# Moved scratch, spread hooks, fewer ones-matmuls, bank-wise waits and early quarters in a fused memory-attention and gated MLP kernel

**Profile.** How to read it: one execution, slowest core, us unless ns; L and a number is a source line. 1 busy time by engine, 2 the same in 40 slices (tenths; PEclk the granted TensorE clock), 3 DMA queues, 4 the chain that set the end, 5 groups by cost and what they waited for, 6 DMA issues and landing times.

```text
span 3027.7 us, 40426 instructions; the slowest of 8 cores (2992.1 to 3027.7 us)
## 1 busy us (share of the span) xinstructions
PE 2921.8 (97%) x13504; PEld 1323.4 (44%) x13504; DVE 1797.9 (59%) x2573; ACT 910.3 (30%) x1220; POOL 254.6 (8%) x480
## 2 busy tenths in 40 slices
PE   8899999999999999989999999999999999998999
PEld 3354444444444444434444444444444444443444
DVE  7465055776776776854544777767645556347336
ACT  3364432112234341233433334423333202110110
POOL 1000000000000000100000000000000000001000
PEclk9999999999999999989999999999999999999999
DMA  9678588887977779867877777786679989869855
GB/s 217 143 150 193 145 157 186 173 167 136 204 156 147 151 149 207 209 120 160 180 163 145 146 147 149 150 198 149 126 162 202 240 197 218 178 153 213 178 108 122
DMA packets 234889, 506.62 MB, mean 167 GB/s; under 512 B 17216, under 2 KB 114624, under 8 KB 230592
## 3 DMA queue, kind: packets, MB, share of 16 engines
q0 software_dynamic: 68544, 241.20, 50.4%
q1 hardware_dynamic: 156928, 210.40, 22.1%
q10 hardware_dynamic: 9216, 52.43, 5.5%
HBM read 616.17 MB, written 122.68 MB: 244 GB/s over the span
## 4 chain that ended last, share of the span: by engine, by line
PE 76%; DMA 10%; DVE 7%; issue 3%; ACT 2%; SPq 1%; ACTq 0%; DVEq 0%; POOL 0%; POOLq 0%
PE ps L1055 60%; PE ps L986 9%; PE ps L1012 5%; DMA ta<-spill_d 2%; DVE ta L1701 2%; DMA spill_d<-stg 2%; DMA res_d<-att 1%; DMA wr<-w_t 1%; DMA ta<-ctxt_d 1%; ACT att L1239 1%; DMA att<-trig_d 1%; DMA att<-ctx_d 1%; DVE att L1640 1%; DVE att L1637 1%; ACT sc L1254 1%
## 5 line engine op out<-in xcount | busy, mean ns | idle before, releaser
L1055 PE MATMUL ps<-ta,wr 128*128 128x512 bf16 x10304 | 2244.0, 380 | 45.2 <-DVE ta L1701 15.8
L1055 PEld LDWEIGHTS ps<-ta,wr 128*128 128x128 bf16 x10304 | 1006.8, 98 | 1275.9 <-issue 75.9
L986 PE MATMUL ps<-wr 128*128 128x512 bf16 x2048 | 455.4, 384 | 28.4 <-DVE ta L1680 26.0
L986 PEld LDWEIGHTS ps<-wr 128*128 128x128 bf16 x2048 | 201.6, 99 | 279.5 <-issue 49.3
L1320 ACT ACTIVATE stg<-ps,cst 128x512 bf16<-128x512 f32 x168 | 114.6, 687 | 534.7 <-DVE ps L1824 279.3
L883 POOL DMA_DIRECT2D wr<-h_t x256 | 135.5, 530 | 1452.2 <-PE ps L1055 1215.9
L1788 DVE TENSOR_TENSOR sc<-ps,sc 128x512 f32<-128x512 f32 x96 | 66.3, 690 | 280.1 <-PE ps L1055 255.6
L1680 DVE SCALAR_TENSOR_TENSOR ta<-ps,cst,sc 128x512 bf16<-128x512 f32 x128 | 92.5, 748 | 191.8 <-ACT sc L1254 118.1
L1310 ACT ACTIVATE sc<-ps 128x512 f32<-128x512 f32 x96 | 56.8, 591 | 446.6 <-PE ps L1055 446.6
L1832 DVE TENSOR_TENSOR ps<-ps,sc 128x512 f32<-128x512 f32 x96 | 66.9, 697 | 205.6 <-PE ps L1055 205.4
L1012 PE MATMUL ps<-wr 128*128 128x512 bf16 x768 | 166.1, 379 | 2.4 <-DVE ta L1680 2.4
(11 more groups left out here) (149 smaller groups left out, 1735.8 us busy)
## 6 DMA issues: line engine op xcount, KB each, us to landing
wr<-h_t POOLq DMA_DIRECT2D x256, 512.0 KB, 8.9
wr<-w_t POOLq DMA_DIRECT2D x96, 512.0 KB, 9.0
spill_d<-stg SPq DMA_DIRECT2D x68, 512.0 KB, 11.8
wr<-fw_t POOLq DMA_DIRECT2D x64, 512.0 KB, 7.9
ta<-spill_d ACTq DMA_DIRECT2D x32, 896.0 KB, 13.5
ctx_d<-att SPq DMA_DIRECT2D x32, 512.0 KB, 8.6
att<-ctx_d SPq DMA_DIRECT2D x32, 512.0 KB, 11.8
ctxt_d<-att SPq DMA_DIRECT2D x32, 512.0 KB, 7.9
```

What stands on the lines that cost most here:

```text
L986: ins = tensor.matmul(psum[2 * q + which][:, 0:C], ring_w(item, 8 * which + k), xn_mov(s, k, half), start=(k == 0), stop=(k == 7))
L1055: ins = tensor.matmul(psum[bank][:, 0:C], ring_w(item, k), ta(slot, k), start=(start and i == 0), stop=(i == nk - 1), skip_group_check=not ...
```

**Old kernel.**

| what | value |
|---|---|
| median of 3 runs | 3263.69 us |
| lowest and highest run | 3024.59 us, 3469.43 us |
| the profiled execution, its own time | 3029.28 us |
| its span, slowest core (core 7) | 3027.7 us |
| spans of the 8 cores | 2992.1 to 3027.7 us |
| TensorE (PE) busy | 2921.8 us, 97% |
| weight loads (PEld) | 1323.4 us, 44% |
| VectorE (DVE) busy | 1797.9 us, 59% |
| ScalarE (ACT) busy | 910.3 us, 30% |
| GpSimd (POOL) busy | 254.6 us, 8% |
| share of the chain that ended last: PE, DMA, DVE | 76%, 10%, 7% |
| HBM traffic | 244 GB/s |

**Task.**

```python
xn = layernorm(x)                                     # 1024 features
# attention branch
magnitude = sigmoid(xn @ W_mag.T + b_mag) * 5.0
phi = random_phases * position * 0.01
mem_r = cumsum(magnitude * xn * cos(phi)); mem_i = cumsum(magnitude * xn * sin(phi))
acc_mag = cumsum(magnitude)
mr, mi = mem_r / sqrt(acc_mag + 1e-8), mem_i / sqrt(acc_mag + 1e-8)
phi_q = phi + xn @ W_q.T + b_q
context = concat([xn * cos(phi), xn * sin(phi),
                  mr * cos(phi_q) + mi * sin(phi_q), mi * cos(phi_q) - mr * sin(phi_q)])   # 4096
h = gelu((layernorm(context) * ln_g + ln_b) @ W1.T + b1)   # W1: 2048 x 4096
attn = xn + h @ W2.T + b2
# feed-forward branch, hidden size 4096
f = silu(xn @ w1 * s1) * (xn @ w2 * s2)
f = gelu(f @ h1 * h1_s); f = gelu(f @ h2 * h2_s); f = f @ w3 * s3
return x + attn + f
```

**Modification.**

1. The scratch of the angle tables (`tr_p`, `tr_e`, `tr_cs`) lies in operand slots 3 and 1 of `TA` instead of `ATT`, and the waits on the residual stores `st_res` and on the table stores `st_trig` move with it.
2. The first steps of half 0's recurrence that fall in the second gated stage are in hooks 1, 3, 5, 7, and then in every hook from 9; before they were in seven of each eight hooks.
3. VectorE adds the three squares, and the ones-matmuls of `mid_sum` are two instead of four.
4. TensorE waits for each PSUM bank before its first use in a stage (`bank_left`), not for all at the stage's start. 64 matmuls of 128 columns run ahead of the first layer norm sum, and the fourth `ln` comes after two groups of the gated stage.
5. The quarters of half 1's context (`EARLY`, loaded for `w1` of half 1) are loaded in `seven_t` at the end of `w1` of half 0, behind the product that leaves them, and no longer in the first unit of `w2` of half 0. The last `c21` and `c12` of a stage before a reload are done by VectorE in the next stage. The four result blocks `seven_w2` of half 0 are stored with two transfers.

```diff
@@ -261,7 +261,7 @@
 _free = {0: _h[28:30] + hooks_of(("h2", 0))[2:-2] + hooks_of(("w3", 0))[2:]
-         + [h for i, h in enumerate(hooks_of(("fw", 1))) if i % 8 != 7],
+         + hooks_of(("fw", 1))[1:9:2] + hooks_of(("fw", 1))[9:],
@@ -517,13 +518,16 @@
     def tr_p(b):
-        return 4096 + C * (b % 2)
+        o = (3 * 16 + 8) * 256 + C * (b % 2)
+        return TAF[:, o:o + C]
...
-        return 5120 + C * (b % 2)
-
-    def tr_cs(b):
-        return 6144 + C * (b % 2)
+        o = (3 * 16 + 12) * 256 + C * (b % 2)
+        return TAF[:, o:o + C]
+
+    def tr_cs(b, first, n):
+        o = (1 * 16 + 12 + 2 * (b % 2)) * C + first
+        return TA[:, o:o + n]
@@ -712,7 +716,7 @@
                     sync.dma_start(out=ap(trig_d, i * 128 * 2 * C, [[2 * C, 128], [1, 2 * C]]),
-                                   in_=ab(tr_cs(i), 2 * C)
+                                   in_=tr_cs(i, 0, 2 * C)
@@ -828,9 +832,17 @@
         def seven_w2(s):
-            for e in r_order(N_OUT[s[0]]):
-                sync.wait_ge(v_r, R_IDX[s, e] + 1)
-                sync.dma_start(out=blk_dram(y_fm, *r_block(s, e)), in_=part(s, e)).then_inc(st_y, 16)
+            if s[1] == 0:
+
+                sync.wait_ge(v_r, R0[s] + 16)
+                landed_b(sync, next_seven(s), "B21", 1)
+                for c in range(2):
+                    sync.dma_start(out=ap(y_fm, c * 8 * 128 * C, [[C, 128], [128 * C, 8], [1, C]]),
+                                   in_=ap(ATT, c * 8 * C, [[ATTP, 128], [C, 8], [1, C]])).then_inc(st_y, 16)
+            else:
+                for e in r_order(N_OUT[s[0]]):
+                    sync.wait_ge(v_r, R_IDX[s, e] + 1)
+                    sync.dma_start(out=blk_dram(y_fm, *r_block(s, e)), in_=part(s, e)).then_inc(st_y, 16)
@@ -942,15 +954,14 @@
             tensor.wait_ge(v_sum, n + 1)
-            tensor.wait_ge(a_sqm, n + 1)
+            tensor.wait_ge(v_sq, n + 1)
...
-            tensor.matmul(psum[7][:, 0:C], ONES, ab(M_SQX), start=(b == 0), stop=False)
-            tensor.matmul(psum[7][:, 0:C], ONES, ab(M_SQM), start=False, stop=False)
-            tensor.matmul(psum[7][:, 0:C], ONES, ab(M_SQM + 256), start=False, stop=(b == 7)).then_inc(p_sum, 1)
+            tensor.matmul(psum[7][:, 0:C], ONES, ab(M_SQX), start=(b == 0), stop=(b == 7)
+                          ).then_inc(p_sum, 1)
@@ -960,6 +971,11 @@
                         mid_sum(step[1])
+
+        def bank_left(bank):
+
+            if bank in bank_free:
+                tensor.wait_ge(*bank_free.pop(bank))
@@ -972,9 +988,10 @@
                 elif t:
-                    for sm, v in bank_free.values():
-                        tensor.wait_ge(sm, v)
-                    bank_free.clear()
+                    bank_left(2 * q)
+                    bank_left(2 * q + 1)
+                if t == 0 and i == 1:
+                    ln(3)
@@ -988,22 +1005,21 @@
                     hook(s, i // 4, (i // 2) % 2)
-            for b in range(6):
-                bank_free["fw", b % 2] = ((a_silu, v_fw)[b % 2], 64 * t + 64)
+            for i in range(61, 64):
+                bank_free[2 * (i % 3)] = (a_silu, 64 * t + i + 1)
+                bank_free[2 * (i % 3) + 1] = (v_fw, 64 * t + i + 1)
...
-            chained = STAGES[STAGES.index(s) - 1][0] in ("sig", "proj")
-            if not chained:
-                for sm, v in bank_free.values():
-                    tensor.wait_ge(sm, v)
-                bank_free.clear()
-            for i in range(16 if kind == "sig" else 32):
+            n = 16 if kind == "sig" else 32
+            for i in range(n):
...
-                if i >= 6 or chained:
+                if i >= 6:
                     tensor.wait_ge(a_fill, f0 + i - 5)
+                else:
+                    bank_left((f0 + i) % 6)
@@ -1012,7 +1028,8 @@
                 ins.then_inc(p_fill, 1)
-            bank_free["fill"] = (a_fill, f0 + (16 if kind == "sig" else 32))
+            for i in range(n - 6, n):
+                bank_free[(f0 + i) % 6] = (a_fill, f0 + i + 1)
@@ -1058,6 +1075,7 @@
             def m1(u):
+                bank_left(banks(u)[0])
@@ -1066,6 +1084,7 @@
             def m6(u):
+                bank_left(banks(u)[1])
@@ -1074,6 +1093,7 @@
             def m5(u):
+                bank_left(banks(u)[2])
@@ -1128,10 +1145,14 @@
             if right_after(s) is not None and right_after(s)[0] not in N_OUT:
-                bank_free["r"] = (v_r, R0[s] + 4 * n)
+                for w in (u - 1, u):
+                    for bank, block in zip(banks(w), ("c11", "c21", "c12")):
+                        bank_free[bank] = (v_r, R_OUT[w, block] + 1)
...
-        for k in range(4):
+        for i in range(64):
+            tensor.matmul(psum[0][:, 0:128], ONES, ONES, start=(i == 0), stop=(i == 63))
+        for k in range(3):
@@ -1152,7 +1173,7 @@
             if k == 4:
-                scalar.wait_ge(a_trig, 8)
+                scalar.wait_ge(st_res, 64)
@@ -1187,10 +1208,10 @@
                         scalar.wait_ge(st_trig[par], 16 * (i // 2))
-                    n = tick(scalar.activation(out=aw(tr_p(i)), in_=aw(tr_e(i)), func=AF.Abs))
-                    scalar.activation(out=ab(tr_cs(i) + 256), in_=aw(tr_e(i)), func=AF.Sin, scale=-TWO_PI)
+                    n = tick(scalar.activation(out=tr_p(i), in_=tr_e(i), func=AF.Abs))
+                    scalar.activation(out=tr_cs(i, C, C), in_=tr_e(i), func=AF.Sin, scale=-TWO_PI)
                     scalar.wait_ge(a_tick, n)
-                    scalar.activation(out=ab(tr_cs(i)), in_=aw(tr_p(i)), func=AF.Sin, bias=vec("hpi"),
+                    scalar.activation(out=tr_cs(i, 0, C), in_=tr_p(i), func=AF.Sin, bias=vec("hpi"),
@@ -1263,7 +1284,9 @@
             if EARLY[nxt] and p == 0:
-                scalar.wait_ge(p_m["m3"], U0[s])
+
+                left_by = {"B11": "m1", "B22": "m4", "B12": "m7", "B21": "m2"}[quarter]
+                scalar.wait_ge(p_m[left_by], U0[s])
@@ -1377,7 +1400,18 @@
             c21(o - 1)
+            after = next_seven(s)
+            after = next_seven(after) if after else None
+            ahead = after is not None and EARLY.get(after, False)
+            if ahead:
+                for par in range(4):
+                    scalar.wait_ge(st_n[par], 16 * 4 * (after[1] + 1))
+                load_b(next_seven(s), "B11", 0)
+                load_b(next_seven(s), "B21", 0)
+                load_b(next_seven(s), "B12", 0)
             c21(o)
+            if ahead:
+                load_b(next_seven(s), "B22", 0)
@@ -1386,12 +1420,9 @@
                 copy_m1(U0[s] + o)
-                if reload and o == 0 and EARLY[nxt] or reload and o == n - 1 and not EARLY[nxt]:
+                if reload and o == n - 1 and not EARLY[nxt]:
...
-                if reload and o == 0 and EARLY[nxt]:
-                    for quarter in ("B11", "B22", "B12", "B21"):
-                        load_b(s, quarter, 0)
@@ -1448,10 +1479,7 @@
             after(shifted[k])
-            if k == 4:
-                vector.wait_ge(st_trig[0], 64)
-                vector.wait_ge(st_trig[1], 64)
-            elif 4 < k < 12:
+            if 4 < k < 12:
@@ -1486,10 +1514,9 @@
         def trig(b):
-            p, e = aw(tr_p(b)), aw(tr_e(b))
+            p, e = tr_p(b), tr_e(b)
...
-                vector.wait_ge(st_res, 64)
@@ -1617,6 +1644,10 @@
             vector.tensor_tensor(out=ab(M_SUM), in0=t1, in1=t2, op=ALU.add).then_inc(v_sum, 1)
+            vector.wait_ge(a_sqm, n + 1)
+            n1 = tick(vector.tensor_tensor(out=ab(M_SQX), in0=ab(M_SQX), in1=ab(M_SQM), op=ALU.add))
+            after(n1)
+            vector.tensor_tensor(out=ab(M_SQX), in0=ab(M_SQX), in1=ab(M_SQM + 256), op=ALU.add).then_inc(v_sq, 1)
@@ -1682,6 +1713,12 @@
                     vector.wait_ge(v_fw, f + 1)
+                    if t == 0 and j == 8:
+
+                        vector.wait_ge(a_trig, 8)
+                    if t == 0 and j == 12:
+                        vector.wait_ge(st_trig[0], 64)
+                        vector.wait_ge(st_trig[1], 64)
@@ -1795,8 +1832,9 @@
-            def out_r(u, which, src):
-
+            def out_r(u, which, src, s=s):
+
+                name, n = s[0], N_OUT[s[0]]
@@ -1818,21 +1856,21 @@
-            def c21(u):
+            def c21(u, s=s):
...
-                if rkind:
+                if s[0] not in T_KIND:
                     vector.wait_ge(v_c21, u + 1)
-                    out_r(u, "c21", bank)
-
-            def c12(u):
+                    out_r(u, "c21", bank, s)
+
+            def c12(u, s=s):
...
-                if rkind:
+                if s[0] not in T_KIND:
                     vector.wait_ge(v_c12, u + 1)
-                    out_r(u, "c12", bank)
+                    out_r(u, "c12", bank, s)
@@ -1854,6 +1892,9 @@
                 u2(u)
+                if o == 0 and came and came[0] not in T_KIND:
+                    c21(u - 1, came)
+                    c12(u - 1, came)
@@ -1901,7 +1942,7 @@
```

(7 more changed lines are left out.)

**Effect.** The kernel now needs 0.81% less time.

The changed kernel took 2997.95 us (median of 4 runs, 2996.36 to 2999.8). The kernel before took 3020.45 and 3024.59 us beside it: the ratio is 0.9919 with a 95% interval of [0.9895, 0.9943], 0.8% faster, about 24 us. Beside the experiments the kernel before took 3021.15 to 3029.75 us in eight more runs, so 24 us is uncertain by a few us.

The account below looks back on a forecast made before the run. The prediction took the kernel as bound by TensorE, 2921.8 of 3027.7 us busy. Its terms, 13 + 15 + 7 + 9 + 3 = 47 us off executions like the profiled 3029.3 us, gave 2980 us, range 2955 to 3025.

Parts of the forecast that it names:

- First gated stage: TensorE's 10.9 us wait for scratch sharing memory with residual stores, plus 2.7 us of clock, both go: 13 us.
- the moved scratch removes the stall: In the first gated stage, moving the angle tables' scratch removes TensorE's standstill until 98 us and the low clock after it.
- Second gated stage: Giving the recurrence's tail room in every other hook saves 9 us of waits and 6 us of clock; normalisation waits stay.
- The clock term: In the second gated stage, 60 us at 0.91 and 100 us at 0.95 cost about 10 us; 6 us counted.
- Squares: Two of four 512-column matmuls per sum go, 32 in all at 0.216 us each: 6.9 us.
- VectorE's adds lie off the path: VectorE's two adds for each sum, replacing matmuls on the squares, were claimed to cost TensorE nothing.
- Early quarters: TensorE idles 11.2 of 70 us at clock 0.95; loads and sums ahead give 7 us and 2 us of clock.
- loads and sums ahead close the gap: For the early quarters, doing loads and sums ahead was to give 7 us of TensorE's 11.2 us idle time.
- Waits per bank and warm-up: Waiting for each PSUM bank separately and the early warm-up together give 3 us.
- The way to the other side: Loads and waits before evictions hold TensorE at stage ends; six 15 us gaps with their clock make 3070 us; slower: 0.06.

**Why the prediction was wrong in its size.**

It forecast 47 us less, 2980 us. The kernel gained 24 us. The direction was right and three of the five terms were about right in size; of the two largest, one was a third of what it was to be and the other was not there. So steps of the mechanism failed, named below, and not only the number.

**The main cause of the measured outcome.** TensorE has less to do and waits less. The largest single part is the squares: 64 ones-matmuls of 512 columns less. With them back alone the kernel took 3005.8 us instead of 2998.0, and its stages (from the first weight load of one to that of the next, mean of the eight cores) 9.8 us more. Next is the part on the early quarters, by its fewer and later stores: with that whole part undone the kernel took 3006.1 us, and `w2` of half 0 and `w1` of half 1 took 6.2 us more. By the times of the whole kernel the two parts weigh alike (7.8 and 8.2 us more); that the squares are the larger one is read from the stages. The first gated stage gave 4.8 us in the profiled execution (250.5 to 245.8), and 3.6 us against the mean of the eight kernels that have this stage alike (246.9, with a scatter of 2.8). The waits per bank gave about 3 us: `sig` of half 1 went from 29.2 to 27.6 us and `proj` of half 1 from 56.7 to 55.3 us in every kernel that has them. That part was not undone by itself. The page shows it in the idle time of the projections' matmuls, before and after:

```profile
L1012 PE MATMUL ps<-wr 128*128 128x512 bf16 x768 | 166.1, 379 | 2.4 <-DVE ta L1680 2.4
...
L1028 PE MATMUL ps<-wr 128*128 128x512 bf16 x768 | 166.1, 379 | 0.0
```

**First gated stage, forecast 13 us, measured 4.8.** The step that failed was that the moved scratch removes the stall. It removed one wait (10.9 us in the mean of the cores) and uncovered the next (5.0 us). The chain of work in the changed kernel, core 5 (start, us, what), shows both:

```profile
66.08 2.30 DVE att L1495
68.44 20.65 DMA res_d<-att
89.55 1.40 SPq L640
91.03 16.96 DMA trig_d<-ta
109.14 0.70 ACT ta L1214
110.52 0.76 DVE ta L1711
```

SyncE stands at its wait for the residual stores until 89.1 us, then issues two input loads, and only then, at 91.0 us, the store of the first angle table, which ScalarE had finished at 84.9 us (its last activation of it starts at 84.21 and takes 0.70 us). ScalarE may not write its third table before that store has landed, at 108.0 us. 6.1 us of this are the place in SyncE's queue, 17.0 us the landing beside the two loads. ScalarE's waits in 60 to 115 us:

```profile
ACT ta L1211 <- DMA trig_d<-ta: 13.4, 1, 13.4
```

ScalarE stands there for 13.4 us with the gated product's activations behind it, and TensorE for 7.0 us; the clock of the stretch from 98 to 125 us was 0.81. With four table buffers instead of two this wait is gone on all eight cores, the stage is 6.8 us shorter (7.9 against the mean of the kernels with two), and the clock of the stretch is 1.00. So 11.5 us were to be had, near the 13 of the forecast, but by two changes and not by one. The Trainium skill, DMA: Bandwidth & Descriptors, section "Anatomy of one DMA — SWDGE (gpsimd) path", says that a wait for a semaphore happens on the issuing sequencer and not in the DMA engines; the row of SyncE at 89.55 us, right after the landing at 89.1, agrees.

**Second gated stage, forecast 15 us, measured none (1.3 us more).** The forecast was 9 us of waits for the recurrence's sums and 6 us of clock, with the waits behind the normalisation unchanged. Two steps failed. The waits for the sums gave 2.6 us (11.1 to 8.5 between the slowest cores, 2.2 in the mean of the eight). And the normalisation did not stay as it was; it got worse. Before, each eighth hook was empty, and the 16 normalisation steps had a break after the fifth and the twelfth. After, they stand in 16 hooks without a break, and the waits for the gated product in this stage grew: on core 7, which the forecast had read, from 15.1 to 22.0 us, in the mean of the eight cores from 13.3 to 20.2 us, and on core 5, before and after:

```profile
PE ps L986 <- DVE ta L1680: 12.6, 12, 2.3
...
PE ps L1003 <- DVE ta L1711: 21.9, 15, 2.4
```

The break shows in the trace of before: behind the two empty hooks, from 1427 to 1454 us and from 1490 to 1517 us, TensorE waits 0.2 us each on core 5. In the changed kernel it waits again every 8 to 17 us up to the stage's end. No run had the new spacing with a break put in, so the break as the cause is read from this and from the old spacing as a whole. The windows of core 5 before, cut from the stage's start (stretch, length, busy us of TensorE, its weight loads, VectorE, ScalarE and GpSimd, TensorE's granted clock, DMA share, GB/s):

```profile
1290.00:1350.00 60.00, 49.51 (x207) 21.20 (x208) 35.80 (x78) 16.92 (x24) 3.17 (x6) 0.91 0.66 131
1350.00:1450.00 100.00, 95.27 (x440) 42.45 (x439) 49.07 (x72) 40.42 (x58) 6.88 (x13) 1.00 0.72 157
1450.00:1546.00 96.00, 87.00 (x391) 38.00 (x390) 47.25 (x69) 41.93 (x62) 6.87 (x13) 0.98 0.72 166
```

and after:

```profile
1280.00:1340.00 60.00, 54.40 (x241) 23.83 (x239) 33.87 (x71) 19.23 (x27) 6.21 (x12) 0.94 0.75 138
1340.00:1440.00 100.00, 91.97 (x424) 40.85 (x421) 47.50 (x78) 36.06 (x53) 6.89 (x13) 1.00 0.63 135
1440.00:1538.00 98.00, 80.90 (x367) 35.05 (x367) 52.41 (x71) 46.28 (x69) 5.81 (x11) 1.00 0.81 185
```

TensorE's idle time in the first stretch fell from 10.5 to 5.6 us, in part because the second wait for the sums now falls in the second stretch, where it rose from 4.7 to 8.0 us. In the third it rose from 9.0 to 17.1 us. The clock rose from 0.91 to 0.94 in the first stretch and from 0.98 to 1.00 in the third: by these rows an estimated 4 us, of the 6 forecast, which the 6.5 us more of idle time took back. With the old spacing put back alone the stage took 257.2 instead of 259.2 us and the kernel 2996.5 instead of 2998.0. The clock term had a flaw of its own: the stretches from 1280 and 1340 us of the one slowest core (0.91 and 0.95) were taken for the stage, and other cores of the same execution stand between 0.95 and 1.00 in the second, this one at 1.00.

**Squares, forecast 7 us, measured 8 to 10.** The matmuls were miscounted: there are 32 sums with two matmuls less in each, so 64 and not 32, 13.8 us at 0.216 us each. The other step, that VectorE's adds lie off the path, failed in `fw` of half 1: with the squares back as matmuls that stage was 2.0 us shorter, and TensorE's waits for the sums 7.1 us instead of 8.5. There the sum is waited for, and two more adds stand ahead of it. The two slips nearly cancelled, so that the size came out about right is luck.

**Early quarters, forecast 9 us, measured 6.2.** The size was roughly right, the cause was not. The step that failed was that loads and sums ahead close the gap. With the loads put back alone the two stages took 0.6 us more, and with the evictions put back alone 0.5 us more. What held the first unit of `w1` of half 1 was the landing of its quarters among sixteen stores of the result, which the forecast had given no share; with those stores put back alone this stage took 197.1 instead of 193.6 us, and the quarters 14.0 us to land instead of 11.1. In `w2` of half 0 it was a load of weights that came late (VectorE waits for it up to 4.9 us before, and not at all in the changed kernel); that wait came back only with the whole part undone.

**Waits per bank and warm-up, forecast 3 us.** About 3 us in `sig` and `proj` of half 1 and 0.8 us at the start (27.2 to 26.4); the size was right.

**The way to the other side** was that loads and waits ahead of evictions open gaps of 15 us at the stage ends. None appeared: `w2` of half 0 and `w1` of half 1 got shorter, `w2` of half 1 stayed at 50.9 us.

**What to carry to other kernels.**

When a buffer conflict is taken away, read what else stands in the same engine's queue behind the transfer that was waited for: what stands there may be waited for next, landing time and all, and the time that you counted is not yours until that one is gone too. When steps are moved among hooks, count how many heavy ones now stand in a row: here TensorE waited 0.2 us in the 27 us behind an empty hook, and every 8 to 17 us where there was none. And when a part of a change moves loads, evictions and stores together, undo each alone and in pairs before one of them gets the credit; here the pair of stores and loads, and that of stores and evictions, are still open.

**What the runs showed of the hardware.**

Beside sixteen stores of 256 KB spread over a stage, loads of 1 MB landed after 14.0 us instead of 11.1, though the two large stores that replaced them carry the same 4 MB; these ran after the loads and took 35.7 us to land, for which SyncE waited (15.9 us) and TensorE did not. And a gap of 7.0 us in TensorE's work came with a granted clock of 0.81 over a stretch of 27 us. On the seven cores with a gap of 4.0 to 7.0 us there the clock was 0.81 to 0.94; it was 1.00 on the one core without, and on all eight cores of the kernel with four table buffers, which has no such gap.
